# Two issuing engines for the row stream of a graph layer

**Profile.** How to read it: one execution, slowest core, us unless ns; L and a number is a source line. 1 busy time by engine, 2 the same in 40 slices (tenths; PEclk the granted TensorE clock), 3 DMA queues, 4 the chain that set the end, 5 groups by cost and what they waited for, 6 DMA issues and landing times.

```text
span 826.8 us, 3045 instructions; the slowest of 8 cores (824.7 to 826.8 us)
## 1 busy us (share of the span) xinstructions
PE 360.9 (44%) x612; PEld 155.8 (19%) x612; DVE 281.1 (34%) x195; ACT 256.1 (31%) x307; POOL 193.4 (23%) x136
## 2 busy tenths in 40 slices
PE   0205353345243352643352534425433526259875
PEld 0102121112121111211121211102111102134354
DVE  0154243234233332432432423423323324243344
ACT  0033233233232332332432423323323323253344
POOL 0892211220320312112203112122022031250001
PEclk9956576676667576676876675767657665769998
DMA  8999999999999999999999999999999999999994
GB/s 261 342 341 338 341 332 341 341 345 347 341 344 346 345 341 345 346 341 346 348 345 347 346 346 347 343 339 344 348 347 347 349 350 344 344 339 338 348 347 143
DMA packets 19891, 278.47 MB, mean 337 GB/s; under 512 B 2208, under 2 KB 2336, under 8 KB 3488
## 3 DMA queue, kind: packets, MB, share of 16 engines
q1 hardware_dynamic: 19440, 277.49, 97.8%
q10 hardware_dynamic: 432, 0.79, 0.4%
HBM read 277.22 MB, written 1.05 MB: 337 GB/s over the span
## 4 chain that ended last, share of the span: by engine, by line
DMA 89%; DVE 8%; issue 1%; PE 1%; SPq 0%; ACT 0%; POOLq 0%; POOL 0%; another core or an unknown queue 0%; DVEq 0%; ACTq 0%
DMA row_ring<-rows 89%; DVE sums L360 8%; PE ps L480 1%; DVE res_mean L378 0%; SPq L216 0%; POOLq L97 0%; POOL rstd L290 0%; SPq L221 0%; DVE res_mean L380 0%; DVEq L359 0%; ACT row_ring L304 0%; SPq L229 0%; ACT res L339 0%; SPq L228 0%
## 5 line engine op out<-in xcount | busy, mean ns | idle before, releaser
L433 PE MATMUL ps<-col_ring 128*128 128x512 f32 x424 | 304.6, 886 | 418.6 <-ACT col_ring L314 418.6
L360 DVE TENSOR_REDUCE sums<-row_ring 128x1 f32<-128x2048 f32 (+2 forms) x115 | 256.5, 2230 | 494.5 <-DMA row_ring<-rows 494.5
L304 ACT ACTIVATE row_ring<-row_ring 128x2048 f32<-128x2048 f32 (+2 forms) x115 | 214.5, 1865 | 516.6 <-DMA row_ring<-rows 516.5
L433 PEld LDWEIGHTS ps<-col_ring 128*128 128x128 f32 x424 | 119.0, 295 | 602.9 <-issue 602.9
L255 POOL TENSOR_TENSOR col_sum<-col_sum,col_ring 128x1024 f32<-128x1024 f32 x56 | 131.0, 2339 | 201.4 <-DMA col_ring<-far_colx 200.4
L259 POOL TENSOR_TENSOR dis<-deg,minus_half 128x1 f32<-128x1 f32 x56 | 32.7, 584 | 400.0 <-DVE deg L366 400.0
L433 PE MATMUL ps<-own 128*128 128x512 f32 x64 | 27.6, 593 | 0.0
L314 ACT ACTIVATE col_ring<-col_ring,dis 128x256 f32<-128x256 f32 x53 | 26.1, 493 | 0.3 <-POOL dis L259 0.3
L304 ACT ACTIVATION_READ_ACCUMULATOR row_ring<-row_ring 128x1 f32 x115 | 21.4, 186 | 0.0
L443 PE MATMUL ps<-wt_sb,xt_sb 128*128 128x256 f32 x12 | 4.7, 569 | 36.2 <-DVE wt_sb L351 36.2
L304 ACT ACT_TABLE_LOAD x1 | 1.3, 1283 | 45.5 <-DMA row_ring<-rows 45.5
(11 more groups left out here) (37 smaller groups left out, 45.7 us busy)
## 6 DMA issues: line engine op xcount, KB each, us to landing
row_ring<-rows SPq DMA_DIRECT2D x111, 2048.0 KB, 22.9
col_ring<-far_colx SPq DMA_DIRECT2D x13, 2560.0 KB, 29.5
own<-own_colx SPq DMA_DIRECT2D x2, 2560.0 KB, 17.3
col_ring<-far_colx SPq DMA_DIRECT2D x1, 2176.0 KB, 26.9
row_ring<-rows SPq DMA_DIRECT2D x1, 1024.0 KB, 18.0
out<-res SPq DMA_DIRECT2D x4, 256.0 KB, 2.7
row_ring<-rows SPq DMA_DIRECT2D x1, 512.0 KB, 13.1
row_ring<-rows SPq DMA_DIRECT2D x2, 256.0 KB, 5.0
```

The costliest lines, as they stand in the source:

```text
L304: act.activation(part, part, ACT.Copy, accum_out=sums[:, j, 1 + 2 * c:2 + 2 * c])\
L360: dve.tensor_reduce(sums[:, j, 2 + 2 * c:3 + 2 * c], row_ring[:, n % SLOTS, width // 2:width], AX_X, ALU.add).then_inc(dve_summed, 1)
L433: ins = pe.matmul(h_ps(h, i), x[:, h * P:(h + 1) * P], columns[:, i * BANK:(i + 1) * BANK], start=first, stop=last)
```

**Timings so far.**

| what | value |
|---|---|
| profiled execution | 828.37 us, span 826.8 us on the slowest core |
| spans of the 8 cores | 824.7 to 826.8 us |
| chain that ended last | row transfers 89%, DVE sums 8%, the rest 3% |
| rows and columns, one queue of SP | 277.49 MB, 97.8% of 16 engines' span |
| HBM read | 277.22 MB, 337 GB/s over the span |
| busy PE / DVE / ACT / POOL | 44% / 34% / 31% / 23% |
| ACT waited for row transfers | 516.5 us |
| last row transfer on the chain ends | 809.35 us |

**Reference program.**

```python
deg = adj.sum(axis=1)
dis = (deg + 1e-8) ** (-0.5)
a_norm = dis[:, None] * adj * dis[None, :]
h = a_norm @ x
y = x + h @ W.T + b
out = (y - mean(y)) / sqrt(var(y) + 1e-5)     # over the 256 features
```

**Modification.** ACT gets a loop of its own that issues the right half of each far panel but the last on ACT's queue: the first two ahead of its sums, and the one of panel j + 2 at the end of its work on panel j, with the same waits for the slot. SP leaves these out and issues the rest as before.

```diff
--- before.py
+++ after.py
@@ -223,6 +223,8 @@
                 load_cols(g)
             for j in range(FAR):
                 for n, half, columns in chunks_of(j):
+                    if j < FAR - 1 and n % CHUNKS > 0:
+                        continue
                     if n >= SLOTS:
                         sp.wait_ge(act_summed, n - SLOTS + 1)
                         sp.wait_ge(dve_summed, n - SLOTS + 1)
@@ -297,6 +299,16 @@
             act.dma_start(bias_sb[:, :], bias).then_inc(consts_in, 16)
             act.dma_start(xt_sb[:, :, :, :], tail_xt).then_inc(consts_in, 16)
 
+            def load_right_half(j):
+                n = j * CHUNKS + 1
+                if n >= SLOTS:
+                    act.wait_ge(act_summed, n - SLOTS + 1)
+                    act.wait_ge(dve_summed, n - SLOTS + 1)
+                act.dma_start(row_ring[:, n % SLOTS, :], rows[j, :, CHUNK:N]).then_inc(rows_in[n % SLOTS], 16)
+
+            for j in range(SLOTS // CHUNKS):
+                load_right_half(j)
+
             def sum_chunk(j, c):
                 n, _, columns = chunks_of(j)[c]
                 part = row_ring[:, n % SLOTS, 0:(columns.stop - columns.start) // 2]
@@ -329,6 +341,8 @@
                     if j == H_AT and c == CHUNKS - 1:
                         act.wait_ge(h_done, H_BANKS)
                         act.activation(h_t[:, 0, :].rearrange("p (i n) -> p i n", n=BANK), h_ps_half(0), ACT.Copy).then_inc(h_read[0], 1)
+                if j + SLOTS // CHUNKS < FAR - 1:
+                    load_right_half(j + SLOTS // CHUNKS)
             for i, t in enumerate(SQUARED_BY_ACT):
                 act.wait_ge(out_sum_done, t + 1)
                 act.activation(squares[:, i, :], out_ps[t], ACT.Square, scale=1.0 / math.sqrt(D),
```

**After the run.** Slower: a run takes 0.62% more time than it did.

The changed kernel took 835.85 us (median of 4 runs, 834.82 to 837.01) against 830.88 us before (4 runs): a ratio of 1.0062, 95% interval 1.0047 to 1.0077. It is slower by about 5 us.

What follows compares the result with a forecast made beforehand. The prediction took the kernel to be bound by its transfers, at 345 GB/s, and summed 830.8 + 0 (gaps) + 0 (rate) + 0 (end) = 830.8 us. It forecast 830.6 us, 80% range 824.5 to 838.5.

Steps and rivals of the forecast that it cites:

- gaps, rate or the end: Whole kernel: bytes, ring slots and arithmetic stay, so only transfer gaps, transfer rate or the end could change the time; each 0.
- The thin case: Left queue put behind by columns: one left half queued, 6.1 us; refill by sum 2.3, issue 0.3, data moving 2.7: 5.3 us.
- the term of 0 for gaps: Row transfers: the queues were to be refilled before running empty, so gaps add 0 to 830.8 us.
- A right half issued late does no harm: ACT's queue: a right half is issued about 4.6 us late, after both row sums, but the left queue is refilled by then.
- The strongest way to slower: Thinner queues: engines running ahead find them empty, losing 0.2 us in each of 55 panels, 842 us; slower overall had chance 0.28.
- No cost of a second queue as such: Transfer rate: 16 engines at full share in 16 KB packets change little with a second queue; 0, allowing 1% either way, 8 us.
- 55 of them and not 54: Issues moving to ACT: about 54 x 0.3 = 18 us of its time, spread over time in which it idles.
- The end is unchanged: End of the kernel: the last panel stays in order on SP's queue, so the 17 us behind its data stay; 0.

**Why the prediction was wrong.**

The forecast was 830.6 us with nothing gained or lost; it took 835.85 us, within the forecast range, but clearly slower.

**The main cause of the slower time.** After the change the left halves share SP's queue with the columns and fall behind the right halves. At about every eighth panel a left half lands while ACT's queue is empty and SP's holds one half, the two refills come, in the dip looked at most closely, 2.4 and 4.5 us later, and the DMA engines run dry and then slow. In the 140 us around five such places the slowest core of the profiled execution moved 2.96 MB less than before, 8.6 us of transfer, and its last sum started 10.5 us later. With a third slot for the left halves alone the time went back to 1.0020 of before; with the extra slot on the right side instead the dry spells stayed and it rose to 1.0132.

**A second, smaller path lies beside it.** The last panels no longer arrive in their order, so that the copies of h, the matmul result that the last matmuls need, start later. With the third left slot, where the dry spells were gone, they started at 796.6 to 800.5 us against 791.0 to 795.5 us before and stood on the chain that ended last, at a ratio of 1.0020. With the end put back in order and the dry spells left, the ratio was 1.0064, as with the change, so this path adds nothing that shows while the dry spells are there. With the column groups issued by SP and ACT in turn the dry spells were gone but for a first one near 60 us, and the kernel still took 1.0098 of before; but this also put the right half that the copies wait for some 10 us behind its left half (2.2 to 8.1 us in the changed kernel), and on its slowest core the 32 matmuls behind the copy took 10.15 us at a granted clock of 0.70, against 7.14 us at 1.00 on a core of the changed kernel. With an ordered end as well it took 1.0039.

Point by point:

- *The transfers bind, and the change can act only through gaps, rate or the end.* Right, and all three moved. Most of the loss of rate was seen right behind the gaps: up to its last 16 KB packet the 16 engines of the slowest core idled only 2.5 us more than before (4.5 against 2.0 us), and for the rest of its 10.5 us they were busy at a lower rate.
- *The thin case: 5.3 us to refill a queue that holds 6.1 us.* This step failed, and with it the term of 0 for gaps. The case was named, and the refill was no slower than forecast: in three dips looked at in detail SP issued it 2.4 to 3.5 us after the landing, and 4.1 to 4.7 us after the landing more than 11 of the 16 engines were at work again. The 6.1 us against which it was set was wrong. The 16 engines don't work in step, a load counts as landed only with its slowest engine, and the fast ones are by then well into the next half. By the 16 completion counts of each load, the first engine of the slowest core had finished the one queued left half 2.7, 2.4 and 4.1 us after the landing in the dips near 61, 177 and 293 us, and not 6.1 us. With 0.8 us to spare in the forecast, that is enough to run dry: at 178.0 us ten of the 16 engines had.
- *A right half issued late does no harm, as the left queue is refilled by then.* It does none by its own lateness (the extra right slot, which lets ACT issue a panel earlier, brought nothing). But in the dips looked at in detail all right halves had landed and waited for their sums, so nothing on ACT's queue stood beside the one left half, and the left queue was not refilled in time.
- *The strongest way to slower: engines ahead of the others find the queues empty; 0.2 us in each of 55 panels, 842 us.* This was the mechanism, put down as the rival. Its size and place were off: a stall of up to about a microsecond at every eighth panel or so in place of a small one at each, and more lost after a stall than in it.
- *No cost of a second queue as such.* Held: with the columns on ACT's queue and all rows on SP's the ratio was 0.9990, and with both queues carrying rows throughout but three left slots it was 1.0020. The Trainium skill ("DMA: Bandwidth & Descriptors", section "Issuing engines are not separate DMA queues") says that DMAs of all issuing engines run on the same 16 engines and interleave, and that several issuers save only the time of the issue. By that rule the change could win nothing; the trace agrees, as the issues of row loads, 0.33 us each, made up 0% of the chain that ended last in the kernel before. ACT took over 55 of them and not 54, which changes nothing.
- *The end is unchanged, since the last panel stays in order.* Failed too. The last panel was watched and not the panel that the h copies wait for, two panels earlier. It arrives in parallel with its neighbour half. With three left slots and no dry spells this path set the end on the slowest core, at a span of 830.1 us with the copy at 798.4 us; with the column groups in turn it did so at 834.4 us with the copy at 801.9 us.

**What to carry to other kernels.**

When a stream that keeps the DMA engines full is split over two queues, count what each queue holds at its worst moment, not the sum: here two queues of two slots were not one of four. Give the queue that also carries other data more depth, and ask of each slack how far the 16 engines are apart, because the fastest had finished the queued half up to 3.7 us before the 6.1 us that the mean rate gives. And a split stream loses its order: look for the work that is hung on one particular piece near the end.

**What the runs showed of the hardware.**

- The engines drift apart while their queues stay filled. Between the first and the last of the 16 completion counts of a row load lie, on average over all cores, 2.1 us from 80 to 160 us and 6.9 us from 720 to 800 us in the kernel before. After the change it is 2.3 to 2.7 us throughout from 80 us on, and with two slots on one queue 1.5 to 1.8 us. Without the dry spells it grew again: to 6.0 us with three left slots, and to 6.8 us with two slots a side and the columns in turn. So it stayed small only where queues ran dry, and the number of slots did not cap it. That a dry spell lets the slow engines catch up would fit, but was not tested.
- The rate stays low after a dry spell, with the engines busy: 262 to 317 GB/s from 180 to 189 us, where 344 was moved before it. In the 12 us after the deepest stalls of core 2 the packets, scaled to 16 KB, took 836 and 880 ns, against 772 in the 12 us before. Over the whole run its mean 16 KB packet took 773 ns against 760 before. Why busy engines are slower then is not settled. With one queue and two slots the mean packet was longer as well, 771 to 774 ns.
- The kernel before moves 345 GB/s per core with all eight cores reading. The Trainium skill ("HBM Reference", section "Specifications (TRN2)") puts the share of a core at about 358 GB/s when both cores of a memory domain stream; the trace lies 4% below it. That a stall on one core costs more than its own idle time near such a limit would fit, but no run here separates the two cores of a pair.
